# A four-layer kernel: layer 1's up products copied from PSUM by VectorE, wide outer products, indirect DMAs in rounds of eight

### What does this kernel compute?

```python
def _L1_ffn_ref(x, W1, b1, W2, b2, scale):
    lt = x[:, 1:17]                       # 16 tokens
    even, odd = lt[:, ::2, :], lt[:, 1::2, :]
    m1 = (even[:, :4, :, None] * odd[:, :4, None, :]).reshape(Bx, Hx, Dx)
    m2 = (even[:, 4:, :, None] * odd[:, 4:, None, :]).reshape(Bx, Dx, Hx)
    h = einsum('bsd,hd->bsh', x, W1) + scale * einsum('bsd,bhd->bsh', x, m1) + b1
    h = gelu(h, approximate=False)
    return einsum('bsh,oh->bso', h, W2) + scale * einsum('bsh,boh->bso', h, m2) + b2
```

### What does the change do?

- Layer 1's up products are now copied as they are from PSUM to SBUF by VectorE, which frees the slot. ScalarE adds the bias and does the gelus in place in SBUF, still in twos, as events of their own after a half's four up products. The down product waits for the gelus instead of for the slot.
- The second outer product is made by four matmuls of 128 columns instead of sixteen of 32, with a strided write to PSUM.
- A round of eight gathers starts only when the one before has landed; before, when the one before that had.
- Each sequence's eight last scatters start only when those of the sequence before have landed; before, all 32 were issued and then waited for.

```diff
@@ -1143,7 +1143,9 @@
             out = [("rows", v), ("even", v), ("outer", v, 0), ("outer", v, 1)]
             for half in range(2):
                 for m in range(0, CH, 2):
-                    out.append([("up", v, half, m), ("up", v, half, m + 1), ("gelu", v, half, m)])
+                    out.append([("up", v, half, m), ("up", v, half, m + 1)])
+                for m in range(0, CH, 2):
+                    out.append([("gelu", v, half, m)])
                 out.append([("down", v, half)])
             return [e if isinstance(e, list) else [e] for e in out + [("gate", v)]]
 
@@ -1234,7 +1236,7 @@
                       "logits", "total", "earlier")
 
         def by_act(e):
-            return e[0] in ("ln_turn", "v", "up", "down", "out_turn") or (e[0] == "out_proj" and not alibi(e[1]))
+            return e[0] in ("ln_turn", "v", "down", "out_turn") or (e[0] == "out_proj" and not alibi(e[1]))
 
         ring_order = []
         for e in order:
@@ -1312,8 +1314,8 @@
             cut0, rest0, cut1, rest1 = (sem(n + k) for k in ("cut0", "rest0", "cut1", "rest1"))
             ln_sum, ln_centre, ln_square, ln_var, ln_std, ln_rstd, ln_norm = (
                 sem(n + k) for k in ("ln_sum", "ln_centre", "ln_square", "ln_var", "ln_std", "ln_rstd", "ln_norm"))
-            rows_loaded, even_s, gate_s, updated = (
-                sem(n + k) for k in ("rows_loaded", "even_s", "gate_s", "updated"))
+            rows_loaded, even_s, gate_s, updated, gelued = (
+                sem(n + k) for k in ("rows_loaded", "even_s", "gate_s", "updated", "gelued"))
             base_in, above_s, base_made, base_s, base_stored = (
                 sem(n + k) for k in ("base_in", "above_s", "base_made", "base_s", "base_stored"))
             summed, m_first, m_second, m_padded = (sem(n + k) for k in ("summed", "m_first", "m_second", "m_padded"))
@@ -1604,10 +1606,10 @@
                                 for k in range(4):
                                     ins = pe.matmul(slot[:, k * P:(k + 1) * P], odd[:, k], even[:, k], start=True, stop=True)
                             else:
-                                for r in range(CH):
-                                    for k in range(4):
-                                        ins = pe.matmul(slot[:, r * P + k * 32:r * P + (k + 1) * 32], odd[:, 4 + k], even[:, 4 + k, r:D:CH],
-                                                        start=True, stop=True)
+                                by_column = slot[:].rearrange("p (r k j) -> p k j r", r=CH, k=4)
+                                for k in range(4):
+                                    ins = pe.matmul(by_column[:, k], odd[:, 4 + k], even[:, 4 + k].rearrange("o (j r) -> o j r", r=CH),
+                                                    start=True, stop=True)
                             ins.then_inc(ring_made, 1)
                         elif kind == "up":
                             _, v, half, m = e
@@ -1618,7 +1620,7 @@
                             _, v, half = e
                             slot = ring(e)
                             pe.wait_ge(*freed_of(("outer", v, 1)))
-                            pe.wait_ge(*freed_of(("up", v, half, CH - 1)))
+                            pe.wait_ge(gelued, CH * (2 * v + half + 1))
                             pe.matmul(slot[:].rearrange("p (t d) -> p t d", d=D), ones_sq[:],
                                       B["l1_b2"].unsqueeze(1).to_broadcast([P, NT // 2, D]), start=True, stop=False)
                             for t in range(NT // 2):
@@ -1728,16 +1730,11 @@
                                      slot[:].rearrange("p (t h e) -> p t h e", t=NT // 2, h=NH)).then_inc(ring_a, 1)
                         elif kind == "gelu":
                             _, v, half, m0 = e
-                            if v == BATCH - 1 and not (half or m0):
-                                act.wait_ge(summed, PIECES)
+                            if not (v or half or m0):
+                                act.wait_ge(w_loaded, 16 * len(first_loads))
+                            act.wait_ge(*freed_of(("up", v, half, m0 + 1)))
                             for m in (m0, m0 + 1):
-                                up = ("up", v, half, m)
-                                if not (v or half or m):
-                                    act.wait_ge(w_loaded, 16 * len(first_loads))
-                                act.wait_ge(*made(up))
-                                if half or v:
-                                    act.wait_ge(*made(("down", v, 0) if half else ("down", v - 1, 1)))
-                                act.activation(hT[:, m], slot_of(up)[:], ACT.Gelu, bias=W["l1_b1"][:, m:m + 1]).then_inc(ring_a, 1)
+                                act.activation(hT[:, m], hT[:, m], ACT.Gelu, bias=W["l1_b1"][:, m:m + 1]).then_inc(gelued, 1)
                         elif kind == "down":
                             _, v, half = e
                             if v:
@@ -1862,6 +1859,13 @@
                                 dve.wait_ge(*made(("down", v - 1, 1)))
                             to, base = (w2_flat, W["l1_w2"][:].rearrange("p c d -> p (c d)")) if which else (w1[:], W["l1_w1"][:])
                             dve.tensor_tensor(to, base, slot[:], ALU.add).then_inc(ring_v, 1)
+                        elif kind == "up":
+                            _, v, half, m = e
+                            if not m and (half or v):
+                                dve.wait_ge(*made(("down", v, 0) if half else ("down", v - 1, 1)))
+                            if v == BATCH - 1 and not (half or m):
+                                dve.wait_ge(summed, PIECES)
+                            dve.tensor_copy(hT[:, m], slot[:]).then_inc(ring_v, 1)
                         elif kind == "out_proj":
                             _, v, half = e
                             if alibi(v):
@@ -2416,8 +2420,8 @@
                         if e[0] == "gather":
                             _, b, q = e
                             k_at = at[e]
-                            if k_at >= 2:
-                                pool.wait_ge(back_s[(k_at - 2) % NB], 16 * PER * TOPK * ((k_at - 2) // NB + 1))
+                            if k_at:
+                                pool.wait_ge(back_s[(k_at - 1) % NB], 16 * PER * TOPK * ((k_at - 1) // NB + 1))
                             if k_at >= NB:
                                 pool.wait_ge(summed, k_at - NB + 1)
                             for t in range(PER):
@@ -2697,7 +2701,6 @@
                     pool.wait_ge(slots_set, 1)
                     for s in seqs:
                         place(pool, s, x3_rows, slots)
-                    for s in seqs:
                         pool.wait_ge(placed[s.b], 16 * NT)
 
                 @block.tensor
```

### What did one profiled run look like?

One profiled execution on the slowest core, in us unless ns is written; L12 is line 12 of the kernel. 1 busy time (PEld: TensorE's weight loads), 2 busy tenths in 40 slices (PEclk: granted clock), 3 DMA queues, 4 the chain that ended last, 5 costly groups with the idle time before them and its releaser, 6 DMA issues. The chain is left out here.

```text
span 2655.9 us, 43050 instructions
## 1 busy us (share of the span) xinstructions
PE 2104.3 (79%) x14843; PEld 1239.4 (47%) x14862; DVE 1667.2 (63%) x3941; ACT 1262.7 (48%) x1917; POOL 837.0 (32%) x1048
## 2 busy tenths in 40 slices
PE   3777777784798998989987689999997994666375
PEld 2455555563244444444444334444435972445275
DVE  6767676762674765756848887777871541545334
ACT  2334434332266666656664355666664540222144
POOL 1335253544010110200200133434233766542433
PEclk8888888887699999999998799999998996878688
DMA  2112100003021020111200011222215531110213
GB/s 67 41 49 57 50 10 2 2 2 106 35 74 31 21 63 21 44 44 35 63 20 21 20 55 54 83 58 82 60 43 174 151 117 40 35 29 16 101 48 100
DMA packets 116406, 140.97 MB, mean 53 GB/s; under 512 B 23729, under 2 KB 94546, under 8 KB 111159
## 3 DMA queue, kind: packets, MB, share of 16 engines
q1 hardware_dynamic: 75391, 92.69, 12.0%
q0 software_dynamic: 13696, 32.02, 3.9%
q10 hardware_dynamic: 27126, 13.75, 1.8%
HBM read 85.64 MB, written 52.21 MB: 52 GB/s over the span
## 5 line engine op out<-in xcount | busy, mean ns | idle before, releaser
L1684 ACT ACTIVATE a_prob<-a_st 128x1024 f32<-128x1024 f32 (+3 forms) x768 | 608.2, 812 | 486.8 <-PE a_st L1542 350.6
L1780 DVE TENSOR_REDUCE a_mpart<-a_mx 128x1 f32<-128x512 f32 (+2 forms) x704 | 453.2, 684 | 119.4 <-PE a_mx L1505 110.7
L1505 PE MATMUL a_mx<-a_ka,a_qa 96*128 96x512 bf16 (+3 forms) x1536 | 428.0, 342 | 77.0 <-DVE a_mpart L1777 25.9
L1539 PE MATMUL a_st<-a_qa,a_ka 96*128 96x512 bf16 (+3 forms) x1536 | 420.8, 336 | 19.5 <-ACT a_prob L1684 12.8
L1777 DVE CUSTOM_DVE_ANT_0 a_mx<-a_mx,mask_wide 128x384 f32<-128x384 f32 (+1 forms) x512 | 308.8, 646 | 130.6 <-PE a_mx L1505 125.8
L1557 PE MATMUL a_acc<-a_prob,a_v_aug 128*9 128x512 f32 (+3 forms) x3072 | 325.8, 500 | 0.0
L1505 PEld LDWEIGHTS a_mx<-a_ka,a_qa 96*128 96x128 bf16 x1536 | 137.6, 100 | 360.1 <-DVE a_mpart L1780 96.8
L1542 PE MATMUL a_st<-w_mask_t,identb 128*128 128x128 bf16 x1024 | 211.5, 226 | 0.0
L1539 PEld LDWEIGHTS a_st<-a_qa,a_ka 96*128 96x128 bf16 x1536 | 149.9, 100 | 118.0 <-ACT a_prob L1684 33.6
L1428 POOL DMA_INDIRECT x_rows<-l_xn,l_slots x128 | 125.0, 977 | 249.2 <-ACT a_prob L1684 238.4
L1964 POOL DMA_INDIRECT b_back<-y_rows,l_slots x128 | 131.9, 1030 | 100.2 <-DVE b_acc L2578 61.2
(11 more groups left out here) (467 smaller groups left out, 4185.2 us busy)
## 6 DMA issues: line engine op xcount, KB each, us to landing
a_qa<-q_parts_dram SPq DMA_DIRECT2D x96, 192.0 KB
a_ka<-k_parts_dram SPq DMA_DIRECT2D x96, 192.0 KB
x_rows<-mask_wide SPq DMA_DIRECT2D x25, 512.0 KB, 3.6
t_xs<-x_rows ACTq DMA_DIRECT2D x40, 256.0 KB, 2.7
y_rows<-t_y POOLq DMA_DIRECT2D x40, 256.0 KB
q_parts_dram<-a_parts SPq DMA_DIRECT2D x24, 256.0 KB
k_parts_dram<-a_parts SPq DMA_DIRECT2D x24, 256.0 KB
t_held<-in_l_experts SPq DMA_DIRECT2D x7, 768.0 KB, 13.3
```

What stands on the lines that cost most here:

```text
L1505: ins = pe.matmul(to, qa[G % NQ][0:QK_PAD, h0 + k, qi * P:(qi + 1) * P], ka[G % NQ][:, h0 + k, lo:hi], start=not masked_first, stop=k == p ...
L1539: ins = pe.matmul(to[:, lo:HALF], ka[G % NQ][:, h, j * P:(j + 1) * P], qa[G % NQ][0:QK_PAD, h, ch * HALF + lo:(ch + 1) * HALF], start=True ...
L1684: act.activation(prob[:, k_at % NP_, 2 * pair:2 * pair + 2, lo:HALF], sring[s % 2][:, :, lo:HALF], ACT.Exp, scale=1.0 if alibi(G // NG) el ...
L1780: dve.tensor_reduce(mpart[:, G % 2, h0:h0 + per, qi, piece], slot[:, 0:per * width].rearrange("p (k w) -> p k w", k=per), X, ALU.max).then ...
```

### How long did it take before?

| what | value |
|---|---|
| median of three runs | 2662.82 us |
| the profiled execution's own time | 2657.76 us |
| its span | 2655.9 us |
| mean granted TensorE clock | 0.887 |
| PE busy (share of the span) | 2104.3 us (79%) |
| PEld busy | 1239.4 us (47%) |
| DVE busy | 1667.2 us (63%) |
| ACT busy | 1262.7 us (48%) |
| POOL busy | 837.0 us (32%) |

### What was predicted before the run?

TensorE was taken to bound layer 1's attention stage, every stall of it paid. From 2663 us, 20 for layer 1 and 13 for gathers and scatters came off, giving 2630 us, range 2595 to 2657.

### What happened to the run time?

Faster: a run takes 2.3% less time than it did.

The kernel after takes 2602.19 us, the median of eight runs (2598.13 to 2607.94); before, beside it, 2664.42 us (2660.76 to 2670.88). The ratio is 0.9768, 95% interval 0.9752 to 0.9783: 62 us less. The profiled execution took 2607.84 us.

What follows compares the result with a forecast made beforehand.

Steps and rivals of the forecast that it cites:

- 20 from layer 1: Layer 1's attention stage: wide outer product 10, freed PSUM slots 16, minus 6 for VectorE's copies, 20 us less.
- 13 from the indirect DMAs: Gathers between layers 2 and 3 and last scatters: 20 us back from pauses against 7 us of waits, 13 us less.
- what the pauses give back: Gathers and scatters: pauses let other engines' instructions through, returning part of ScalarE's 52.9 and 34.0 us waits; 20 us, uncertain.
- the copies with the moved gelus: Layer 1 attention: VectorE's copies free PSUM slots, about 16 us back to TensorE; 32 copies cost perhaps 6 us.
- The gathers' landing waits: Between layers 2 and 3: fifteen landings of 2 to 3 us fit in GpSimd's 61.2 us of waiting for VectorE.
- The last scatters: Last attention stage: the last 32 scatters gain three landing waits, 7 us that may show.
- The wide outer product: Layer 1 attention, second outer product: 64 narrow products become 16, about 12 us less, 10 us after the strided write.

### Why was the prediction right in direction and range, and wrong in two terms?

The forecast was 33 us less, 20 from layer 1 and 13 from the indirect DMAs. Measured were 62 us less, 2602 us, none from layer 1. The direction and the range held; the time lay far below the likeliest, as two of the terms were badly off, in opposite directions: what the pauses give back, and the copies with the moved gelus. That it stayed inside the range, 7 us from its lower end, is partly luck: had layer 1 given its 20 us too, the kernel would have been near 2582 us, outside of it.

**The main cause.** Before, GpSimd issues gathers without a pause, one every 1.31 us, and for over 40 us on end TensorE gets one product through about every 2 us (its drip), where 64 of them take 7 to 8 us without that. With nothing changed but that each round of eight gathers waits for the one before to land, the kernel took 2604 us where before took 2658 (0.9797), and the stage between layers 2 and 3 went from 301.1 to 244.8 us. The prediction saw this path, from waits for which the trace names nobody, and called it uncertain; it counted 20 us. That is the term that was mis-sized most: the gathers' part alone is 54. It had 52.9 us of ScalarE's waits during the gathers and 34.0 us in the last stage before it, and priced what would return at less than a quarter of them. Nobody could name the releaser, but the waits stood in the rows with their full size. For the gathers that size was the better estimate, 52.9 against 54, though no run shows that these are the same microseconds; in the last stage it was not, where 34.0 us went and the stage got 7.2 us shorter.

**What about the pauses does it.** Not the wait for the last round's landing. With pauses of about 0.7 us after every second gather, and no wait for landing added, the kernel took 2602 us where before took 2655 (0.9805). With a pause after each gather the drip was gone as well, but GpSimd at 2.01 us a gather set the stage's end, and only 0.4% remained. With landings before every second round only, 16 gathers in a row, the stage took 257.0 us and the ratio was 0.9861. Whether the gaps count or only the lower rate is open: the mean distance of the gathers, 1.31, 1.46, 1.58, 1.66 and 2.01 us in the five kernels, orders the harm as well as the length of the unbroken run does. What the gathers hold up in the other engines was not found. One candidate is the fetch of instructions: the Trainium skill, "Runtime: NRT & Kernel Launch", section "Instruction fetch mechanics", says that each engine's sequencer fetches its program by a DMA queue of its own while it executes. The trace doesn't bear it out: of the kernel before it holds gather packets and no instruction packet at all between 2190 and 2260 us, so the drip neither began, at 2200 us, nor ended, at 2247 us, with a fetch that the trace shows. With nothing changed but the gathers' wait, instruction packets come among the gathers, at 2200 to 2205 and at 2225 to 2230 us, and there is no drip.

**The gathers' landing waits cost nothing**, as predicted. GpSimd waited 33.9 us for fifteen landings where before it had waited 61.2 us for VectorE; that wait is gone.

**The last scatters** were to cost 7 us in waits for landing; their stage got 7.2 us shorter. Before, TensorE's products were done at 2498 us, but VectorE and ScalarE, which wait for them, went on only at 2517 and 2530 us; the 32 scatters ended at 2526 us. After, with a pause after each eight, they go on at once. ScalarE's last copy of the stage starts at 2468 us, and the end is now set by GpSimd's scatters and the loads behind them, so the three landing waits, 7.8 us, are now paid there; the first lines are the kernel before, the second the kernel after:

```profile
2517.12 0.29 DVE L2776 TENSOR_TENSOR a_kv<-a_pskv,w_head_mask 128x128 f32<-128x128 f32 x1 [21.30 <-remote]
2517.33 0.23 DVE L2777 TENSOR_SCALAR a_kv<-w_head_ones,a_pskv 128x16 f32<-128x16 f32 x1
2530.44 1.01 ACT L2795 COPY a_qT<-a_psq 128x1024 f32<-128x1024 f32 x1 [34.01 <-remote]
```

```profile
2455.40 0.29 DVE L2779 TENSOR_TENSOR a_kv<-a_pskv,w_head_mask 128x128 f32<-128x128 f32 x1 [1.26 <-PE a_pskv L2720]
...
2456.27 1.01 ACT L2798 COPY a_qT<-a_psq 128x1024 f32<-128x1024 f32 x1 [1.51 <-PE a_psq L2723]
...
2468.09 0.59 ACT L2803 COPY l_s_att<-a_psq 128x512 f32<-128x512 f32 x1 [1.87 <-PE a_psq L2743]
2496.05 0.95 ACTq L2245 DMA_DIRECT2D t_xs<-x_rows  x2
```

This part was not run alone: that it carries the change of its stage is read from these rows. In the seven traces with the scatters as before, the stage took 66.4 to 70.9 us, against 62.9 us after, so the gain of this stage is 3.5 to 8.0 us.

**The wide outer product** was to give 10 us. Alone it gave 0.9953, 8 to 16 us. This term was right.

**The copies and the gelus** were to give 16 - 6 = 10 us. They cost about 15 us (6 to 24), from layer 1's part whole (1.0009) over the outer product alone (0.9953). This step failed, by its sign. The reasoning was that freed slots let TensorE go on while ScalarE changes tables. It does go on, to the next scores, and waits there: its wait for gelus of 25.6 us is gone, and its wait for exps went from 11.4 to 30.7 us. All of ScalarE's work of a gelu pair is still there, sixteen loads of 1.283 us, the gelus, sixteen loads back, and an exp can't run in it. The Trainium skill, "ScalarE: Activation LUTs", section "What ACT_TABLE_LOAD costs", has about 1283 ns for such a load, which this trace agrees with. On top came what the sum had at 6 us, VectorE's 32 copies of 0.69 us, and what it had not at all: a lower clock. In the stretch of 693 to 1405 us TensorE's mean granted clock was 0.96 or 0.97 in six kernels without the copies and 0.93 and 0.94 in the two with them; the clock has two levels, 1.2 and 2.4 GHz. In the kernel after TensorE waited 2.2 us, to 825.1 us, for an exp that stood behind gelus and table load; in the stretch of 822 to 829 us its mean granted clock was 0.76, so about half of it passed at the lower level. Of 829 to 833 us it was busy 1.39 us, and from 833 to 836 us it ran at the lower level for most of the time, until from 836 us on it had its full clock:

```profile
822.00:829.00 7.00, 4.52 (x31) 1.83 (x31) 2.82 (x10) 5.63 (x9) 0.00 (x0) 0.76 0.01 4
...
836.00:846.00 10.00, 10.00 (x78) 5.96 (x77) 5.71 (x16) 2.88 (x5) 0.00 (x0) 1.00 0.01 2
```

```profile
829.00:833.00 4.00, 1.39 (x9) 0.49 (x7) 2.16 (x6) 3.97 (x5) 0.00 (x0) 0.90 0.00 0
833.00:836.00 3.00, 3.00 (x17) 2.74 (x16) 0.00 (x0) 1.32 (x2) 0.00 (x0) 0.57 0.02 5
```

By the two levels 0.03 of 712 us is up to 21 us of TensorE's work, an estimate from these rows, and enough for the 15. That the clock is the cause is argued, not shown: no run held it fixed, and none took the copies without the moved gelus or the other way round.

### What carries over to other kernels?

When engines that have nothing to do with each other crawl or wait for nobody while GpSimd issues indirect DMAs back to back, look at TensorE's timeline for single instructions with even gaps, and put gaps into GpSimd's stream where GpSimd has slack; size them against that slack, as 0.7 us for every gather was too much and 0.7 us for every second was enough. A wait of the bounding engine that is taken away is worth nothing if the engine it waited for keeps the same work in front of the next thing it must give. Take small parts of a change apart: here one part was worth about 12 us and its neighbours cost about as much.

### What was not expected of the hardware?

- A gap of about 0.7 us more on GpSimd after every second gather, of 1.31 us each, was worth 52 us of 2655, though in the worst stretch (2200 to 2250 us of the kernel before) the gathers moved 43 GB/s and took 15.1% of the DMA engines' time.
- The order in which it hits: the first 16 gathers did no visible harm to TensorE; the 17th was issued at 2199.9 us, and TensorE's first gap of 1.6 us opened at 2200.6 us. With a wait for landing after each sixteen gathers the harm was smaller, but there.
- Kernels with the same code up to there had attention stages of 1329.7 to 1336.1 us in five traces. A difference of 6 us between two single traces of this stage is no finding.
- TensorE's listed waits of 693 to 1405 us sum to 59.3 us before and 59.1 us after, though nearly half of them, those for gelus, are gone: others took their place to within 1 us. Yet the stage got no shorter, and the mean granted clock of the stretch fell from 0.96 to 0.93.
